# A different interleaving of the seven stages on all five engines of a two-layer attention and feed-forward kernel

## The diff under test

Only the strings in `ORDER` change, for all five engines (sp issues the DMAs). Each string has as many letters of each stage as before, so that every instruction, tile, buffer and semaphore stays; what differs is the order in which an engine takes the steps of different stages. Steps of one stage keep their order. The strings of TensorE, ScalarE, GpSimd and VectorE now have a part that repeats exactly with the period of one group (108 letters on TensorE); before, successive groups differed in details. The core of the diff (rows of each engine left out at "..."):

```diff
 ORDER = {
     "sp": (
-        "nnnnnnnnmnnnannmnannnnmbbnnnnbbnnmbbbndbnnannnmbbbnnabncnadnnmdbbbbnnnnnnmacbbndbbnnnmnncbnbbbandnmannncbnbb",
...
+        "annnnmnnnnnnnnnmnnnnannmnbbnnnbbnanmdbbnbnnbnnanmdbbnbnbcnnnanmdbbbbncnnnnamdnbbbbnnnmcadnnnbbbbnnncamdnnnbb",
...
     ),
     "pe": (
-        "wwwnnnnnnmnmmnmmmmmmnmnnaamamamaaamamamaaamamamaaamamamnmamamammnanmnmamaambaabmamaabmaambamabmmamambaambama",
-        "mbnambamammmbnannmamaadmadadmbmbmadmbdmdbmaambaaammdmbcdmccabmacbaaccabccacamnaccabcaaccaccacamccaaccacmccdm",
...
-        "cdcdbccccbccamaccndmabdcmdbacnnmabmnccdacbcdcmcamcccmcbcmccmcacmccmcccmamcaacmaccamaccaacaccacabcaacbacccdbc",
-        "cdcbcdccccbcamancdcamdbcmdbacnmnambnccdacbcdcmcamccmccmbcccamccmccmcccmamcaacmaccamacacaccaccaabcaacbacccdbc",
-        "dccdbcccccbcamaccdnambdmcdbacnnmabmnccdcbacdcmcamccmccabcmccmccmccmcccmamcaacaccamacmcaaccaccacabcaabacccdbc",
-        "dccdbcccmbccacadccmandbcmdbacnmnabmnccdcbacdcmcamccmccbcmccamccmccmcccmamcaacamccamaccaaccacacabcaacbacccdbc",
...
+        "wwwnnnnnnnnmmmmaammamamnaanmnmamammamaaammamamaaammamamnammaaaamamnamnaanmmmbmambamambaaambamambaaamambamnab",
+        "mabaaambammmmnmbnmnmaaamamadadmadabmmbamdmbdmdbmaabaaamdmbmdccambcamcbanmccbaccaaccaccacbccccanmcanncaccamcc",
...
+        "ccbdccmcdbccamccacmcbamccaacbcamccabmcccmcbamccaaccamccbamccamnamccaccdaadmccdmccmccamccdccdcdbcaccbancabann",
+        "ccbdccmcdbccamccacmcbamccaacbcamccabmcccmcbamccaaccamccbamccamnamccaccdaadmccdmccmccamccdccdcdbcaccbancabann",
+        "ccbdccmcdbccamccacmcbamccaacbcamccabmcccmcbamccaaccamccbamccamnamccaccdaadmccdmccmccamccdccdcdbcaccbancabann",
+        "ccbdccmcdbccamccacmcbamccaacbcamccabmcccmcbamccaaccamccbamccamnamccaccdaadmccdmccmccamccdccdcdbcaccbancabann",
...
     ),
     "act": (
-        "wwnwwnnnnnnnnnnaanaanaaaaaaaaaaaannananaanababaabababbabbaabababababnnbbabbnannaaaddabdbadbbdbbaabbaabdcbbdc",
...
+        "wwwwnnnnnnnnnnaaaanannaaaaaaaaaaannaaaanaanbnabaabbaabbaabbaabaabnbbabnabababbnaannaadadabdbadbbdbbaabbaabdc",
...
     ),
     "pool": (
-        "nnnnnnnnnnannnnabbnnnnaddbbdddccncnccadbcbcdndcccncccddcccccccccddcbacbcncncnccndcddcccccccnnccdaccbdbcnccnd",
...
+        "nannnnnnnnnnnnanbbnnnnadbdbdddncccncncncabcbdcddcccccccncddccnccnncabcbdcddcccccccddccnccccccdnccdbcbcdcancn",
...
     ),
     "dve": (
-        "wnnwnnnnnnnwnnnnnnnnnnnnnnnwnnmnnnnnnmnnnnnnnmnnnmnmnmmmmmnnmnmmannnnnmanmnmwnmanammnnnnnaammmmannamnnmambmb",
...
+        "nwnwwwwnnnnnnnnnnnnnnnnnnnnnnnnnnnnnnnnnnnnnnnnmmmmnnmmmmaanmnmnmnnmnnmnnmnnanannmnmnmnmaammmmamanmnnnabbmmm",
...
     ),
 }
```

More of the change, by code:

```diff
@@ L67 @@
     "sp": (
-        "nnnnnnnnmnnnannmnannnnmbbnnnnbbnnmbbbndbnnannnmbbbnnabncnadnnmdbbbbnnnnnnmacbbndbbnnnmnncbnbbbandnmannncbnbb",
-        "nbdnmnannnnbdcbbbnnmnnbbannbcbanndnnmbbbnbcncndnnnmbndabnbbnmnnnnbabcbnbcndnnnmbbanbbnncdmnnnbadbbbbcbdbbcbb",
-        "bdbcdacc",
+        "annnnmnnnnnnnnnmnnnnannmnbbnnnbbnanmdbbnbnnbnnanmdbbnbnbcnnnanmdbbbbncnnnnamdnbbbbnnnmcadnnnbbbbnnncamdnnnbb",
+        "bbnnncamdnnnbbbbnnncamdnnnbbbbnnncamdnnnbbbbnnncamdnnnbbbbnnncamdnnnbbbbnnncamdnnnnbbbbnncaamdnnbbbbcdbbbbcd",
@@ L71 @@
+        "dbbbcbcc",
     ),
     "pe": (
-        "wwwnnnnnnmnmmnmmmmmmnmnnaamamamaaamamamaaamamamaaamamamnmamamammnanmnmamaambaabmamaabmaambamabmmamambaambama",
-        "mbnambamammmbnannmamaadmadadmbmbmadmbdmdbmaambaaammdmbcdmccabmacbaaccabccacamnaccabcaaccaccacamccaaccacmccdm",
-        "cdbmcdcmbcccamabnmdcadbcadcbcamcccamabnandcabccdcmccabcmcambcanmccmaccmbccmccaccaaccaccacadcaccacdcccccdcccb",
-        "cacbcacadbcdnaabdccamcbmacannaadbcccdmccbamccambanacmcbaccaacmamcbcmccmcacmccamcacaccacmcdmcdmccmdcccbmcccbm",
@@ L77 @@
-        "ccamcbadncmdbaacdbcaccamamnanbacdmccbccmdcmcabmcacmbacnacmcccacbacacmacamamcaacamccacaccaaccaccbdccbdcccdbcc",
-        "cacabdnaacdmbcdcmacbmacmancbmnamdcbcadcaaccambcccmaccmccmcbmccccmncmcccmamcaacaccamaccaaccaccacabaacbacccdbc",
-        "dccdbccccbccamanccdmabdcmdbacnmanbmnccdacbccdmcamccmccmbccacmccmccmcccmamcaacmaccamaccaacaccacabcaacbacccdbc",
-        "cdcdbccccbccamaccndmabdcmdbacnnmabmnccdacbcdcmcamcccmcbcmccmcacmccmcccmamcaacmaccamaccaacaccacabcaacbacccdbc",
-        "cdcbcdccccbcamancdcamdbcmdbacnmnambnccdacbcdcmcamccmccmbcccamccmccmcccmamcaacmaccamacacaccaccaabcaacbacccdbc",
@@ L82 @@
-        "dccdbcccccbcamaccdnambdmcdbacnnmabmnccdcbacdcmcamccmccabcmccmccmccmcccmamcaacaccamacmcaaccaccacabcaabacccdbc",
-        "dccdbcccmbccacadccmandbcmdbacnmnabmnccdcbacdcmcamccmccbcmccamccmccmcccmamcaacamccamaccaaccacacabcaacbacccdbc",
-        "dccbcdccbccacmacdcnmdabcmdbacnmnabmnccdacbccdmcamccmccbmcccamccmccmcccmamcaacmaccamaccaaccaccacabaacbacccdbc",
-        "dccdbcccccbcamaccdnmbdmacdbacnmanbmnccdcabcdcmcamccmccbcmccmcacmccmcccmamcaacmaccamacaaccaccacabcaacbacccdbc",
-        "cdcccbdcccbccamcadcdambdcabcmcacbcccmcbadccmcdcamccmbcacccmcccmamcaaccacmcacadcmdaacdmcccbmccmbaccacmabcdaac",
@@ L87 @@
-        "dbccdbcaccacaccbdacbdcaccacbcccccbccccccccbcccccccccccccccccbcccbdcccdbcccdccccbcccdcccbdccdcbccccbccccbdccc",
-        "dcbcccccccccbccccccccccdccccdccdccccccdccdccccdccccccccccdccccccccdccccccccccccccccccccccccccccccccccccccccc",
+        "wwwnnnnnnnnmmmmaammamamnaanmnmamammamaaammamamaaammamamnammaaaamamnamnaanmmmbmambamambaaambamambaaamambamnab",
+        "mabaaambammmmnmbnmnmaaamamadadmadabmmbamdmbdmdbmaabaaamdmbmdccambcamcbanmccbaccaaccaccacbccccanmcanncaccamcc",
+        "amccmbdadbaadcmccbcmcacmcbacmccdabmcacadmccbdmccbamccaccabnmcdbamccadccaacabmcaccmancananmccamccacmcadbmadac",
@@ new lines @@
+        "bdmccccbccmccabmcccmcdbmcdmcdmcbacmcacbmcaccbdaccmccbmcdcccmcaccabccacnaccacaaccaccdccdmccdcmcccabmcadbcdaan",
+        "dbmcamccabcmccabnnmdacacdmbcmcccbcmccbamccamccbmccamccaaccbamccamcanaccaccdaadccdccccaccdccdcdbcaccbancabann",
+        "mcbcdmcccdbccmaccacmcbaccaacbcamccabmccmccbmacmcaaccamccbamccamnamccaccdaadmccdmccmccaccdccdcdbcaccbancabann",
+        "ccbdmcccdbccamccacmcbamccaacbcamccabmcccmcbamccaaccamccbamccamnamccaccdaadmccdmccmccamccdccdcdbcaccbancabann",
+        "ccbdccmcdbccamccacmcbamccaacbcamccabmcccmcbamccaaccamccbamccamnamccaccdaadmccdmccmccamccdccdcdbcaccbancabann",
@@ new lines @@
+        "ccbdccmcdbccamccacmcbamccaacbcamccabmcccmcbamccaaccamccbamccamnamccaccdaadmccdmccmccamccdccdcdbcaccbancabann",
+        "ccbdccmcdbccamccacmcbamccaacbcamccabmcccmcbamccaaccamccbamccamnamccaccdaadmccdmccmccamccdccdcdbcaccbancabann",
+        "ccbdccmcdbccamccacmcbamccaacbcamccabmcccmcbamccaaccamccbamccamnamccaccdaadmccdmccmccamccdccdcdbcaccbancabann",
+        "ccbdccmcdbccamccacmcbamccaacbcamccabmcccmcbamccaaccamccbamccamnamccaccdaadmccdmccmccamccdccdcdbcaccbancabann",
+        "ccbdccmcdbccamccacmcbamccaacbcamccabmcccmcbamccaaccamccbamccamnamccaccdaadmccdmccmccamccdccdcdbcaccbaccabacc",
@@ L89 @@
+        "dcbcdccambccmcaccambcaacambcamccbmccmccabmcaccaccamcbamccamcamccacdadaccdmccmccamccdcmdccdbcaccbaccabaccdcbc",
+        "dccacbccaccacbaacacbcaccbccbcccaccaacbaccacacacaccadccdccdcccccccccccbcccbdccdbcccccbdcccbccccccccbccccbcccd",
+        "bccdcbcccccccccccbcccccccccccdcccdccdcccccdccdccdccccccccccdccdccccccccccccccccccccccccccccccccccccccccccccc",
         "ccc",
@@ L102 @@
-        "cdcaccaccccaacaccadaccdacccbdcabcababdccbadbccbbaccabccacdbbdacbbcccbcbcccbcbccccccccccccccccbcbcdccbbdccdbc",
-        "cbcccdbcccbdcbccbccbcbccbdcbccdbcbbcccccccccccdccdcccccdcdcccdcccccccccccdcccccdcccccccccccccccccccccccccccc",
+        "wwwwnnnnnnnnnnaaaanannaaaaaaaaaaannaaaanaanbnabaabbaabbaabbaabaabnbbabnabababbnaannaadadabdbadbbdbbaabbaabdc",
+        "babcbabccdnbcbcanbcbacaccacccancnnaccaccacbdadbaccbdbccabcbaccbcabcdabdccbbcacabcbcanbcbdbnbacdcacacaccanann",
+        "ccacacadbdacbcbccbdccbcbccabcdbcdbcacbbaccbcbcacbdbcccbcbdcaccaacnnccacaccacdcdccdccabcadbcdabnbaccbbaccbcba",
@@ new lines @@
+        "ndbaccdbcbcbcbcacbcbcacbcbancacaccacannaccdadcccdccacdccdbcacbancbbabcbndnccbcbccadbcacacbcbacabcbcccbabcacb",
+        "baccacaccannaccdadcccdccacdccdbcacbancbbabcnbdcnccbbccadbcacacbcbacabcbcccbabcacbbaccacaccannaccdadcccdccacd",
+        "ccdbcacbancbbabcnbdccncbbccadbcacacbcbacabcbcccbabcacbbaccacaccannaccdadcccdccacdccdbcacbancbbabcnbdccncbbcc",
+        "adbcacacbcbacabcbcccbabcacbbaccacaccannaccdadcccdccacdccdbcacbancbbabcnbdccncbbccadbcacacbcbacabcbcccbabcacb",
+        "baccacaccannaccdadcccdccacdccdbcacbancbbabcnbdccncbbccadbcacacbcbacabcbcccbabcacbbaccacaccannaccdadcccdccacd",
@@ L104 @@
+        "ccdbcacbancbbabcnbdccncbbccadbcacacbcbacabcbcccbabcacbbaccacaccannaccdadcccdccacdccdbcacbancbbabcnbdccncbbcc",
+        "adbcacacbcbacabcbcccbabcacbbaccacaccannaccdadcccdccacdccdbcacbacbcbacdbcbcccbbacdcabcacababcbcbccabcbcacbbca",
+        "cacaccacacddacccdccacdcdcbcacbacbcbacdbcbcccbabccadbcacababccbcbcbcbabcbcaccaaccacaaccdccdccdcccccccbccbdccb",
+        "bccdcbcbcbcbcccbccccbcbcbcbcdcbbdcccbcbccccccccccccccdcdccdcccdccdcccccccccdcdcccccccccccccccccccccccccccccc",
         "cccc",
@@ L112 @@
```

(23 more changed lines are left out.)

## What the kernel has to compute

```python
x = x + L0_xattn(layernorm(x), ctx)   # 16 heads of 8, RMS norm on q and k, softmax, projection
x = x + L0_ffn(layernorm(x))          # inputs rounded to 8 bits, ternary weights, depthwise conv of 3, silu
x = x + L1_xattn(layernorm(x), ctx)   # one head of 128, softmax, fused linear of [x, attention]
x = x + L1_ffn(layernorm(x))          # 8 experts of width 256, gated by a softmax over the experts
```

## The kernel as it stood

| | |
|---|---|
| time, median of 3 runs | 1241.17 us (1239.85 to 1242.51) |
| the profiled execution: its own time, its span | 1241.17 us, 1238.9 us |
| TensorE (PE) busy | 1096.5 us, 89% |
| VectorE (DVE) busy | 1037.0 us, 84% |
| ScalarE (ACT) busy | 836.4 us, 68% |
| GpSimd (POOL) busy | 695.7 us, 56% |
| residual add of the first attention (L1224), once per group | starts from 106.3 to 1102.1 us, x16 |
| 0 to 160 us: PE busy, DVE busy | 84.5 us, 109.6 us |
| 1040 to 1239 us: PE busy | 189.0 us |

### Profiler output for the unedited kernel

The page is one execution under the profiler, slowest core; times in us unless marked ns, Lnnn a source line. Parts: engine busy times, 40 slices in busy tenths (PEclk is TensorE's granted clock), DMA queues, the critical chain, the costliest instruction groups (busy, mean ns, idle before and its releaser), DMA issues.

```text
span 1238.9 us, 27184 instructions
## 1 busy us (share of the span) xinstructions
PE 1096.5 (89%) x9701; PEld 770.9 (62%) x9701; DVE 1037.0 (84%) x2728; ACT 836.4 (68%) x1685; POOL 695.7 (56%) x827
## 2 busy tenths in 40 slices
PE   2266678999999899898999989999989999999998
PEld 2234345666757576575767567576756667767675
DVE  4767887898999989999899889989998988878653
ACT  2144647777858686776767677777867777867655
POOL 3213133658493746657475745748474747576775
PEclk9578879999999999999999999999999999999999
DMA  6221203122121211222201121231211122020200
GB/s 196 52 48 46 48 19 62 29 43 61 33 51 40 46 35 46 40 59 38 61 12 47 38 42 44 54 60 24 60 35 26 25 54 43 2 51 2 43 10 9
DMA packets 151397, 53.63 MB, mean 43 GB/s; under 512 B 116832, under 2 KB 150624, under 8 KB 150880
## 3 DMA queue, kind: packets, MB, share of 16 engines
q1 hardware_dynamic: 149248, 47.82, 17.9%
q10 hardware_dynamic: 2016, 4.08, 0.9%
HBM read 24.73 MB, written 4.19 MB: 23 GB/s over the span
## 4 chain that ended last, share of the span: by engine, by line
PE 60%; DVE 26%; ACT 6%; issue 3%; POOL 2%; DMA 1%; ACTq 0%; SPq 0%; POOLq 0%; DVEq 0%
PE py L783 12%; PE pa L633 3%; PE pa L597 3%; PE pg L773 3%; DVE moe L1363 3%; DVE q_st L1202 3%; PE pg L775 3%; PE pg L774 3%; PE pu L773 3%; PE pu L774 3%; PE pu L775 3%; PE pb L680 2%; DVE xn L1251 2%; PE pa L623 2%; ACT probs L849 2%
## 5 line engine op out<-in xcount | busy, mean ns | idle before, releaser
L1000 POOL TENSOR_TENSOR moe<-moe 128x512 f32<-128x512 f32 x256 | 330.1, 1293 | 296.5 <-ACT moe L931 180.8
L783 PE MATMUL py<-wd_s,moe 128*128 128x128 f32 x1856 | 249.4, 278 | 3.0 <-ACT side L927 1.7
L783 PEld LDWEIGHTS py<-wd_s,moe 128*128 128x128 f32 x1856 | 235.7, 192 | 26.2 <-issue 3.9
L915 ACT ACTIVATE tg<-pg 128x512 f32<-128x512 f32 x232 | 139.9, 603 | 86.3 <-PE pg L775 84.0
L1202 DVE TENSOR_REDUCE q_st<-pa 128x4 f16<-128x480 f32 x256 | 168.1, 657 | 26.1 <-PE pa L597 24.0
L1363 DVE SCALAR_TENSOR_TENSOR moe<-tg,pg 128x512 f32<-128x512 f32 x232 | 157.5, 679 | 30.3 <-ACT tg L915 27.8
L849 ACT ACTIVATE probs<-pa 120x512 f32<-120x512 f32 x256 | 139.3, 602 | 26.2 <-PE pa L623 25.9
L931 ACT ACTIVATE moe<-pu 128x512 f32<-128x512 f32 x232 | 140.2, 604 | 19.0 <-PE pu L775 16.1
L597 PE MATMUL pa<-kbd,qht 128*128 128x480 f16 x256 | 99.3, 388 | 28.2 <-DVE q_st L1202 25.6
L773 PE MATMUL pg<-x4h,wg_h 128*128 128x512 f16 x232 | 89.3, 385 | 12.5 <-DVE moe L1363 11.2
L955 POOL TENSOR_SCALAR xn<-x,lnm,lnr 128x128 f32<-128x128 f32 x192 | 97.3, 519 | 2.6 <-POOL lnr L950 0.7
(11 more groups left out here) (196 smaller groups left out, 2604.5 us busy)
## 6 DMA issues: line engine op xcount, KB each, us to landing
kbd<-kht SPq DMA_DIRECT2D x512, 3.8 KB
xin<-in_x SPq DMA_DIRECT2D x16, 256.0 KB, 3.0
xres<-in_x SPq DMA_DIRECT2D x16, 256.0 KB, 3.1
out_x<-acc SPq DMA_DIRECT2D x16, 256.0 KB, 2.6
ctxt_a<-in_ctx_t SPq DMA_DIRECT2D x16, 240.0 KB, 3.1
ctxt_b<-in_ctx_t SPq DMA_DIRECT2D x16, 240.0 KB, 3.4
ctxn_b<-in_ctx SPq DMA_DIRECT2D x16, 240.0 KB, 4.2
wd_s<-in_wd ACTq DMA_DIRECT2D x1, 1024.0 KB, 9.1
```

Of the source, the lines that this page charges most:

```text
L783: mm = pe.matmul(moe_y(g, e)[:, j, :], hu[:, u % 3, j * S:(j + 1) * S], wd_s[:, u, :], start=(half == 0 and j == 0), stop=(half == 1), ski ...
L915: act.activation(tg[:, u % 2, 0:wide], moe_bank("g", g, u)[:, 0:wide], ACT.Tanh, scale=0.5 / WSCALE)\
L1000: pool.tensor_tensor(hu[:, u % 3, 0:wide], gw[:, u % 3, 0:wide], us[:, u % 3, 0:wide], ALU.mult)\
```

## Expected

The prediction took TensorE to bound the steady state, with VectorE close behind. From 1241.2 us it took 12 us off in the steady groups, about 0 in the prologue and 0 in the tail: 1229 us, range 1206 to 1254.

## On the chip

Change in run time: +1.3%.

The changed kernel took 1258.39 us, median of 4 runs (1257.11 to 1260.49), against 1241.84 us (1239.85 to 1245.32): the ratio is 1.0132 with an interval of 1.0104 to 1.0161. It is slower by 16.4 us; 1229 us was forecast, with a range of 1206 to 1254. The profiled execution has a span of 1255.6 us, against 1238.9 us. One execution of one experiment (changed start, old order behind it) took 1852.71 us at a granted clock of 0.56, where all others show 0.949 or more, and is left out of its median and ratio.

What follows compares the result with a forecast made beforehand.

Steps and rivals of the forecast that it cites:

- The prologue nets to about 0: Start of the kernel: earlier low halves of the weights against the residual add and later maxima, net about 0 us.
- VectorE's early work on the weights: Prologue: low weight halves made before the first qb, taking 2.28 us of wg_l on VectorE off the chain.
- GpSimd's residual add: Prologue: it now stands ahead of the first normalisation, counted against the gain without a size of its own.
- the 42 steps of two groups: Prologue: all 42 steps of two groups' n stand ahead of the first maximum, counted against the gain, no own size.
- About 1 us of the 3.9 us per group goes in 12 steady groups, -12 us: Steady part from 320 us: better spacing cuts TensorE's idle time by about 1 us per group, -12 us.
- the reasons: Steady part: most TensorE idle is waits on VectorE (14.1, 8.6, 4.4 us); the new order spaces producers and consumers better.
- Busy time stays: Whole kernel: the change removes no instruction, so busy time stays and only the idle part can move.
- The tail: End of the kernel: TensorE-bound in both orders, 189.0 of 199 us, so 0 us.
- The forecast's own counter-case: Steady part: strict period makes VectorE serve one handover late per group, 1253 us; chance of slower overall 0.34.

## Afterwards

### Why the prediction was wrong

**The main cause is the order of the first 95 us.** With that piece alone put back to the old order the changed kernel is 1.0030 of the kernel before (1.0011 to 1.0049) instead of 1.0132 (1.0104 to 1.0161): about 1.0%, or 12.7 us of the 16.4, goes. Put alone into the old kernel, the same piece costs 0.54% (0.37 to 0.72), 6.7 us at 1244 us. The two numbers differ by about as much as their intervals allow. Whether there is an interplay with the order behind is open, the more so as the old kernel's median was 1241.84 us beside the change itself and 1244.2 us beside the two exchanges; by the plain times of the changed kernel, 1258.39 and 1247.92 us, the piece is worth 10.5 us.

**"The prologue nets to about 0" is the step that failed.** It weighed VectorE's early work on the weights as a gain against GpSimd's residual add as a small loss, and gave no number to the second. In the trace the add made everything behind it 6.7 us late: 2.9 us of waiting until its load had landed at 23.0 us, when the first normalisation could have begun near 20.1 us, 2.64 us of its own, and 1.2 us by which the normalisation itself became longer (3.76 instead of 2.51 us). With the add put back behind the normalisation the first key bias add came at 28.3 us again instead of 35.1 us, and the kernel was 1.0096 instead of 1.0132 of the one before. The saving on VectorE was real and stood in the wrong place: the 2.28 us of the weights' low half had been taken off a later step, but two such instructions at 22 to 28 us ran against GpSimd's add and normalisation, and the qb behind them waited for TensorE anyway, which waited for GpSimd.

**Neither of the two held the first group up much alone.** With the residual add moved ahead in the old kernel, where VectorE is idle at that time, the add took 1.26 us instead of 2.64 us, the normalisation 1.74 instead of 3.76 us, and the kernel was 1.0014 of the old one (1.0 to 1.0027). With the early work on the weights kept and the add put back, the first qb started at 26.67 us, where it was 26.68 us in the old kernel; no run had the early weights as its only change. The prediction weighed the two from a trace in which they didn't meet.

**The late first maxima were seen and not priced.** The prediction named the 42 steps of two groups that stand ahead of the first reduction, and didn't see that SyncE loads the half of the key blocks that is needed second first. TensorE's first maximum came at 62.87 us instead of 46.54 us, 16.3 us later, of which the late normalisation explains 6.7; SyncE's issue of the second half took 11.8 us ahead of the first half. The two causes, loads and VectorE's order, hide each other: with the loads and the add put right, TensorE's wait for the loads (14.2 us up to 170 us in the changed kernel) was gone, and its wait for VectorE's reductions was 24.0 us, where it was 10.0 us in the changed kernel and 19.5 us in the old one. That kernel was 1.0111 of the old one and gained nothing over the one with the add alone put right, but its profiled execution also lost some 6.5 us to a VectorE step that stood during a memset of GpSimd, so the worth of the loads stays open. How the rest of the start's loss is shared between these two was not separated; no kernel put VectorE's order or the loads alone right.

**"About 1 us of the 3.9 us per group goes in 12 steady groups, -12 us" failed too.** The pace of the groups is read from two instructions that occur once in each; before:

```profile
L1224 DVE TENSOR_TENSOR x<-pa,xres_b x8: 650/680/692, 349.6 to 837.2; 128x512 f32<-128x512 f32 x8
L1336 DVE TENSOR_TENSOR x4l<-pa,x4h x8: 675/681/684, 392.4 to 890.8; 128x512 f16<-128x512 f32 x8
```

and in the changed kernel:

```profile
L1224 DVE TENSOR_TENSOR x<-pa,xres_b x8: 667/692/692, 363.6 to 860.4; 128x512 f32<-128x512 f32 x8
L1336 DVE TENSOR_TENSOR x4l<-pa,x4h x8: 629/680/682, 400.0 to 888.4; 128x512 f16<-128x512 f32 x8
```

Over seven groups that is 69.7 and 71.2 us per group before, 71.0 and 69.8 us after: 70.4 us on average in both. (The 66.4 us of the prediction was an average over all groups, and most of all held the faster ones at the start: L1224 goes from 106.3 to 349.6 us in the first four steps, 60.8 us each, and from 837.2 to 1102.1 us in the last four, 66.2 us each. At 70.4 us the steady stretch of 720 us holds ten groups, not 12.) TensorE was idle for 42.9 us from 320 to 1040 us, against 40.6 us. Of the reasons, the first half was right: the wait for the quantised input fell from 14.1 to 3.8 us. What was missed is that other waits on VectorE, busy for 650 to 658 of 720 us, would take its place: the waits for gate products, maxima and expert sums rose together from 13.2 to 27.7 us. That one step served earlier there makes another one later is the likely reading; no run changed the steady part alone.

**"Busy time stays" failed by 5.9 us.** TensorE was busy for 1102.5 us instead of 1096.5 us with the same instructions. Its granted clock reached the full 2.4 GHz in the slice from 220 to 240 us instead of 200 to 220 us: it was 0.73 and 0.91 in the two slices ahead of that, against 0.91 and 1.00 before. TensorE was idle for 8.8 us more ahead of 320 us, so a late start may have cost clock as well; that link is read from the traces only.

**The tail, "0 us", held as far as idle time goes:** TensorE is idle for 10 us from 1040 us on in both. It had 17.0 us more left to do there, 206.0 against 189.0 us. The order behind the first 95 us costs 0.30% by itself (0.11 to 0.49); where in it was not isolated. In the profile the first attention's residual add runs 14.0 us late at the fifth group and 23.8 us late at the last (1125.9 against 1102.1 us), while the gate input of the middle groups (L1336, 888.4 against 890.8 us) is on time, so the changed order reaches its end with more of the last groups left to do. The order behind the start does this: with the old first 95 us put back, the last group's residual add ran at 1122.2 us. That the cost of this order lies there is read from the traces only.

**The forecast's own counter-case** (1 us more of waiting in each of 12 groups, 1253 us) named the right side and the wrong place: the steady part lost 2.3 us in all.

### What to carry to other kernels

When fixed per-engine orders change, walk the first group through all engines and give every step that now stands ahead of a critical one its landing time, not only its duration: a filler that is ready late in the timeline holds back everything behind it. Steps that are cheap apart can be dear together when GpSimd and VectorE work on SBUF at the same time, so price them in the pairing that the new order makes. In a steady part where the second engine is over 90% busy, as here, expect that better spacing of one handover may only move the wait to another.

### What the runs showed of the hardware

GpSimd and VectorE held each other up. GpSimd's add of 128x512 took 1.26 us with VectorE idle and 2.64 us when it started at 23.00 us, within VectorE's wg_l (22.23 to 24.51 us); VectorE's next one, wu_l, took 3.15 us instead of 2.28 us. The ends are near those of turns, each at its undisturbed length: 24.51 + 1.26 = 25.8 us for the add (measured 25.6), 25.64 + 2.28 = 27.9 us for wu_l (27.8), 27.78 + 1.74 = 29.5 us for the four normalisations (29.4). More striking, VectorE's 128x512 step from f32 to f16 took 7.00 us instead of 0.43 us when GpSimd's memset of 6.49 us ran. It was in flight when the memset began, started at 21.90 against 22.13 us, and ended 0.3 us after it. In the kernel with only the residual add put back the same step was through at 22.02 us, ahead of the memset at 22.28 us, so between these two executions a quarter of a microsecond decided over 6.5 us. How often this happens between executions is open.

The Trainium skill, SBUF — State Buffer, Who interferes with whom, says that VectorE and GpSimd share one port pair that is locked for a whole instruction: a tensor_scalar on VectorE in a two-port mode contends with any GpSimd instruction, one with two SBUF inputs only with a GpSimd instruction that reads SBUF. The traces agree as to who meets whom: the tensor_scalar stood for the whole memset, and wg_l (two SBUF inputs) and the add, which reads, took turns. With only the residual add put back, wg_l and wu_l took their 2.28 us each during the memset, which only writes, and in the kernel before, VectorE's qb and kb adds, which read one input from PSUM, ran at 0.69 us during it; both fit as well. In one point the measurement differs: the section gives the pair to the one that issues first, and here VectorE's step is recorded 0.23 us ahead of the memset and yet ended behind it, so the recorded starts don't tell who goes first.
